# Building the adjacency matrix from two packed groups of edges, with the in-degrees as an extra column, and starting the first aggregation by row tiles

### What is the reference?

```python
x  = x + _L0_gnn_ref(_layernorm(x), edge_index, W_l, b_l, W_r, gamma, beta)

def _L0_gnn_ref(x, edge_index, W_l, b_l, W_r, gamma, beta):
    src, dst = edge_index[0], edge_index[1]
    agg = segment_sum(x[src], dst, n)              # sum over the in-edges
    cnt = segment_sum(ones(E), dst, n)             # in-degree
    mean_agg = agg / maximum(cnt, 1.0)[:, None]
    h = mean_agg @ W_l.T + b_l + x @ W_r.T
    ...                                            # batch norm over the nodes, gamma, beta
    return relu(h) + x
```

### Which lines change?

- `PACK` becomes 6144 and there are two groups of ten rounds. Counts stay within 2^24 because each packed sum starts from -BELOW_ZERO: the first tile of a group has a 126th one-hot row with that value.
- The one-hot for the source tiles is read 127 columns wide (`RD`); column 625 is all ones. So the products and `AT` have two more rows, and the last row of the last row tile (k = 4) holds the in-degree of every node.
- ACT reads the first group's banks once (`low0`) and derives `high0` from it in SBUF. DVE rounds `high0` and takes it off `low0`, in single pieces between rounds of one-hots. POOL no longer takes part.
- The layer norm's statistics are taken by DVE between rounds; ACT writes the normalised rows `XN` (line 1715). x + XN is done after the aggregation.
- After the last group, tile by tile in the order 4, 0, 1, 2, 3: ACT reads the bank (`high1`), PE adds `low0` to the bank by a product with the identity (line 1214), DVE rounds `high1` and writes both halves of one row tile of `AT`.
- In-degrees: five small PE products take the degree row into 125 by 5 (line 1218), DVE computes on 5 columns, ACT scales the identity with them (line 1729), and PE spreads them over all partitions (line 1232). The first aggregation group's five products (`gather`) stand between these steps.
- POOL's constants: nine before the edges, two soon after, and the other 14 after the aggregation. PE runs `keep(7, 2)` first. SP issues the load of x ahead of the fill of `slots_in`.
- In a later stage the five degree products, three DVE instructions and POOL's wait for them are gone (they are done here).

```diff
-PACK = 4096
+PACK = 6144
+HALFWAY = ROUNDS // 2
+EDGE_GROUPS = ((0, HALFWAY), (HALFWAY, ROUNDS))
+RD = R + 2
+        TURN_ORDER = (4, 0, 1, 2, 3)
+        EDGE_BANK = (tuple(range(T)), (6, 7, 0, 1, 5))
+        AGG_BANK = (4, 0, 1, 2, 3, 7, 5, 6)
+        EARLY_CONSTS = 9
@@ SP
             sp.dma_start(idxi, A["edges"]).then_inc(S("ld_idx"), 16)
-            sp.wait_ge(S("fill"), 1)
+            sp.dma_start(X[:], A["x"]).then_inc(S("ld_x"), 16)
+            sp.wait_ge(S("consts"), 2)
@@ POOL
-            for g in range(2):
-                pool.wait_ge(S("edge_vec"), EDGE_PREP + g + 1)
-                c(pool.tensor_tensor(sums[g], sums[g], quot[g], ALU.subtract))
-            c.sync()
-            c(pool.tensor_tensor(quot[0], quot[0], quot[1], ALU.add))
-            c(pool.tensor_tensor(sums[0], sums[0], sums[1], ALU.add))
             ln(0)
+            power(dinvr[:], degr[:], T, S("deg_vec"), 2)
+            pool.wait_ge(S("agg_done"), 8)
+            later_consts()
@@ PE
+            pe.wait_ge(S("consts"), 1)
+            keep(7, 2)
...
+            turn_tile(0)
+            turn_tile(1)
+            for i, k in enumerate(TURN_ORDER):
+                pe.wait_ge(S("cnt_a"), 2 * T + i + 1)
+                pe.matmul(bank[0:RD, EDGE_BANK[1][k], 0:NH], ident[0:RD, 0:RD], low0[:, k], start=False, stop=True,
+                          skip_group_check=True).then_inc(S("edge_pe"), 1)
+            pe.wait_ge(S("adj"), 2)
+            for t in range(T):
+                mm = pe.matmul(bank[0:R, 5, t:t + 1], ATD[:, 4, t * R:(t + 1) * R], ident[0:RD, RD - 1:RD], start=True, stop=True)
+            gather(0, 4)
+            pe.wait_ge(S("adj"), 4)
+            gather(0, 0)
+            turn_tile(2)
...
+            pe.wait_ge(S("rcnt"), T)
+            for t in range(T):
+                mm = pe.matmul(bank[:, 5 if t < 4 else 6, t % 4 * R:(t % 4 + 1) * R], ones[0:R, :], rcntd[:, t], start=(t % 4 == 0),
+                               stop=(t in (3, 4)), skip_group_check=True)
+            pe.wait_ge(S("adj"), 10)
+            gather(0, 3)
+            for j in range(1, len(GROUPS)):
...
+                for k in TURN_ORDER:
+                    gather(j, k)
@@ ACT
+            for k in range(T):
...
+                act.activation(low0[:, k], bank[0:RD, EDGE_BANK[0][k], 0:NH], ACT.Identity, bias=below[0:RD, 0:1]).then_inc(S("cnt_a"), 1)
+            for k in range(T):
+                act.activation(high0[:, k], low0[:, k], ACT.Identity, scale=1 / PACK, bias=below[0:RD, 4:5]).then_inc(S("cnt_a"), 1)
+            for t in range(T):
+                act.activation(XN[:, t], X[:, t], ACT.Identity, scale=rstd[0:R, t:t + 1], bias=shift0[:, t:t + 1]).then_inc(S("x0"), 1)
+            for i, k in enumerate(TURN_ORDER):
+                act.wait_ge(S("edge_pe"), T + i)
+                act.activation(high1[:, k], bank[0:RD, EDGE_BANK[1][k], 0:NH], ACT.Copy, scale=1 / PACK).then_inc(S("cnt_a"), 1)
@@ DVE
-            dve.wait_ge(S("consts"), CONSTS)
+            dve.wait_ge(S("consts"), 3)
...
+            rounds(1, 4)
+            dve.wait_ge(S("ld_x"), 16)
+            c(dve.bn_stats(st[0:R, 0], X[:, 0]))
+            rounds(4, 6)
...
+            rounds(12, 14)
+            edges(dve.tensor_scalar(high0, high0, ROUNDER, ROUNDER, ALU.add, ALU.subtract))
...
+            rounds(14, 16)
+            lows(0, 2)
+            rounds(16, 18)
+            lows(2, 4)
+            rounds(18, 19)
+            lows(4, 5)
+            rounds(19, 20)
...
+                dve.scalar_tensor_tensor(out=ATD[:, k, NH:N], in0=high1[:, k, 0:N - NH], scalar=float(2 * WHOLE), in1=high0[:, k, 0:N - NH],
+                                         op0=ALU.add, op1=ALU.add).then_inc(S("adj"), 1)
+                dve.wait_ge(S("edge_pe"), 2 * T + i)
+                dve.scalar_tensor_tensor(out=ATD[:, k, 0:NH], in0=high1[:, k], scalar=-float(PACK), in1=bank[0:RD, EDGE_BANK[1][k], 0:NH],
+                                         op0=ALU.mult, op1=ALU.add).then_inc(S("adj"), 1)
```

More of the change, by code:

```diff
@@ L1170, in _ @@
                     edge_tile(g, s, 8 * (hi - 1) + 2 * s + 2, last=(s == 3))
-            pe.wait_ge(S("consts"), CONSTS)
-            pe.wait_ge(S("edge_vec"), EDGE_PREP + 6)
-            for i, (lo, hi) in enumerate(HALVES):
-                for k in range(T):
-                    mm = pe.matmul(bank[:, 5 + i, 0:hi - lo], ones[0:R, :], AT[:, k, lo:hi], start=(k == 0), stop=(k == T - 1))
-                mm.then_inc(S("deg_pe"), 1)
-            ln_to_feats(0)
-            feats_ready(0)
-            pe.wait_ge(S("deg_vec"), 4)
@@ L1181, in _ @@
-            for j, (m, lo, hi) in enumerate(GROUPS):
-                if j == 5:
-                    pe.wait_ge(S("xw_done"), 2)
-                for k in range(T):
-                    mm = pe.matmul(bank[:, j, 0:hi - lo], XN[:, k, m * P:(m + 1) * P], AT[:, k, lo:hi], start=(k == 0), stop=(k == T - 1))
-                mm.then_inc(S("agg_full"), 1)
+            pe.wait_ge(S("consts"), EARLY_CONSTS + 2)
+            turn_tile(0)
+            turn_tile(1)
+            pe.wait_ge(S("edge_vec"), EDGE_PREP + 1 + T)
@@ L1215, in _ @@
             pe.wait_ge(S("msk_act"), 2 * T)
-            for t in range(T):
-                mm = pe.matmul(bank[0:R, 7, t:t + 1], degrow[:, t * R:(t + 1) * R], ones[0:1, 0:1], start=True, stop=True)
-            mm.then_inc(S("deg_pe"), 1)
             ln_to_feats(2)
@@ new lines, in _ @@
+            turned_tile(0)
+            turned_tile(1)
+            act.wait_ge(S("deg_vec"), 5)
+            for t in range(T):
+                act.activation(rcntd[:, t], ident[0:R, 0:R], ACT.Copy, scale=rcnt[:, t:t + 1]).then_inc(S("rcnt"), 1)
+            turned_tile(2)
+            turned_tile(3)
+            turned_tile(4)
+            act.wait_ge(S("deg_pe"), 2)
+            for b, lo, hi in ((5, 0, 4 * R), (6, 4 * R, N)):
+                act.activation(rcntb[:, lo:hi], bank[:, b, 0:hi - lo], ACT.Copy).then_inc(S("rcnt"), 1)
@@ L2297, in _ @@
                         one_hots(s, lambda at: bass.ds(i * 4 + (at + s), 1))
[L2298 to L2299 removed]
+            c = Chain(dve, S("ln_vec"), LN[0])
+            for s in range(4):
+                one_hots(s, lambda at: slice(at + s, at + s + 1))
+            rounds(1, 4)
             dve.wait_ge(S("ld_x"), 16)
[L2301 to L2304 removed]
@@ new lines, in _ @@
+            rounds(4, 6)
+            c(dve.bn_stats(st[0:R, 1], X[:, 1]))
+            rounds(6, 8)
+            c(dve.bn_stats(st[0:R, 2], X[:, 2]))
+            rounds(8, 10)
+            c(dve.bn_stats(st[0:R, 3], X[:, 3]))
+            rounds(10, 12)
+            c(dve.bn_stats(st[0:R, 4], X[:, 4]))
+            moments(c)
+            rounds(12, 14)
+            edges = Chain(dve, S("edge_vec"), EDGE_PREP)
+            dve.wait_ge(S("cnt_a"), 2 * T)
+            edges(dve.tensor_scalar(high0, high0, ROUNDER, ROUNDER, ALU.add, ALU.subtract))
@@ new lines, in _, with lows @@
+            dve.wait_ge(S("pow"), POW["ln0"])
+            c(dve.scalar_tensor_tensor(out=shift0[:], in0=mv[0:R, :, 0], scalar=-1.0, in1=rstd[0:R, :], op0=ALU.mult, op1=ALU.mult))
+            assert c.n == LN[1]
+            edges.sync()
+            def lows(a, b):
+                for k in range(a, b):
+                    edges(dve.scalar_tensor_tensor(out=low0[:, k], in0=high0[:, k], scalar=-float(PACK), in1=low0[:, k],
+                                                   op0=ALU.mult, op1=ALU.add))
@@ L2322, in _ @@
+            dve.wait_ge(S("x0"), 2 * T)
             for c in range(C):
```

293 lines of the change are left out of this document (156 added, 137 removed).

### What did one profiled run look like?

The page is one execution under the profiler, slowest core; times in us unless marked ns, Lnnn a source line. Parts: engine busy times, 40 slices in busy tenths (PEclk is TensorE's granted clock), DMA queues, the critical chain, the costliest instruction groups (busy, mean ns, idle before and its releaser), DMA issues. The chain is left out here.

```text
span 1734.0 us, 26295 instructions
## 1 busy us (share of the span) xinstructions
PE 1624.5 (94%) x8731; PEld 1261.6 (73%) x8731; DVE 1254.5 (72%) x2086; ACT 937.7 (54%) x1592; POOL 296.9 (17%) x266
## 2 busy tenths in 40 slices
PE   7779899999998999889999999998899999999998
PEld 6658676687885788557878856585578888888886
DVE  7972765246574566569999967444589999999998
ACT  1122445433461355127999935431267878878874
POOL 2200553001120012038500120100081000000003
PEclk9889898999999999999999999999999999999999
DMA  9001000003100000224783150002235509945003
GB/s 300 40 0 49 1 1 1 13 1 134 50 2 30 8 1 2 97 62 150 252 310 140 50 204 1 0 1 101 118 84 227 239 18 373 364 195 236 18 24 95
DMA packets 42175, 173.08 MB, mean 100 GB/s; under 512 B 10187, under 2 KB 10440, under 8 KB 26617
## 3 DMA queue, kind: packets, MB, share of 16 engines
q1 hardware_dynamic: 28678, 153.68, 23.5%
q0 software_dynamic: 8960, 10.29, 2.2%
q10 hardware_dynamic: 4464, 8.13, 1.2%
HBM read 275.47 MB, written 19.25 MB: 170 GB/s over the span
## 5 line engine op out<-in xcount | busy, mean ns | idle before, releaser
L676 POOL DMA_INDIRECT sb_W<-slots_out,sb_slus x20 | 31.5, 1576 | 543.6 <-DMA slots_out<-sb_rC 538.1
L1436 ACT ACTIVATE sb_rF<-sb_rF,sb_nmx 125x625 f32<-125x625 f32 (+4 forms) x120 | 89.5, 746 | 45.0 <-DVE sb_nmx L1940 44.9
L758 PE MATMUL bank<-sb_ones 128*128 128x512 f32 x216 | 99.7, 611 | 7.8 <-DVE sb_rC L2454 6.3
L622 POOL TENSOR_TENSOR sb_rstd<-sb_ve,sb_half 125x5 f32<-125x5 f32 (+1 forms) x17 | 18.9, 1114 | 511.1 <-DVE sb_ve L1861 253.6
L367 DVE TENSOR_TENSOR sb_rA_r<-sb_W,sb_rA_r 128x1024 fp32r<-128x1024 f32 x68 | 83.2, 1224 | 12.2 <-ACT sb_rA_r L1535 12.0
L1940 DVE CUSTOM_DVE_ANT_0 sb_rF<-bank,sb_rG 125x625 f32<-125x625 f32 x80 | 61.5, 807 | 36.1 <-PE bank L850 35.2
L367 DVE TENSOR_TENSOR sb_rB_r<-sb_W,sb_rB_r 128x1024 fp32r<-128x1024 f32 x68 | 83.6, 1229 | 0.0
L367 DVE TENSOR_TENSOR sb_XT_r<-sb_W,sb_XT_r 128x1024 fp32r<-128x1024 f32 x68 | 83.1, 1223 | 0.0
L1159 PE MATMUL bank<-sb_rA 125*125 125x313 bf16 x400 | 61.9, 320 | 21.5 <-DVE sb_rA L2280 18.3
L1535 ACT ACTIVATE sb_rA_r<-sb_W 128x1024 fp32r<-128x1024 f32 x68 | 71.6, 1053 | 19.0 <-DMA sb_W<-in_w_m 16.4
L758 PEld LDWEIGHTS bank<-sb_ones 128*128 128x128 f32 x216 | 41.0, 196 | 56.0 <-issue 47.9
(11 more groups left out here) (524 smaller groups left out, 4878.7 us busy)
## 6 DMA issues: line engine op xcount, KB each, us to landing
sb_W<-in_w_m SPq DMA_DIRECT2D x204, 1024.0 KB
sb_rDE<-in_w_m SPq DMA_DIRECT2D x17, 1024.0 KB
sb_rC<-slots_in SPq DMA_DIRECT2D x33, 256.0 KB, 2.7
sb_W<-in_w_g SPq DMA_DIRECT2D x8, 1024.0 KB, 4.9
slots_out<-sb_rC ACTq DMA_DIRECT2D x31, 256.0 KB, 2.1
slots_in<-sb_rC SPq DMA_DIRECT2D x1, 4608.0 KB, 14.9
sb_W<-in_w_a SPq DMA_DIRECT2D x4, 1024.0 KB, 30.6
sb_W<-in_w_m SPq DMA_DIRECT2D x2, 2048.0 KB, 18.9
```

The costliest lines, as they stand in the source:

```text
L622: pool.tensor_tensor(dst, src, half8[0:src.shape[0], :].broadcast_to([src.shape[0], k]), ALU.pow).then_inc(S("pow"), 1)
L676: pool.indirect_dma_start(out=G[r][k][:, t], out_offset=None, in_=YS[0:P * KEPT[r]], in_offset=bass.IndirectOffsetOnAxis(ap=slus[:, k, t:t ...
L758: pe.matmul(bank[:, b, :], ones[:], ones[:, 0:1].broadcast_to([P, D]), start=True, stop=True)
L1436: act.activation(SM[:, s % 4, 0:kn], SM[:, s % 4, 0:kn], ACT.Exp, scale=-1.0, bias=nmx[:, s:s + 1], accum_out=dens[:, s:s + 1]).then_inc(S ...
```

### How long did it take before?

| | |
|---|---|
| runs | 1740.13, 1736.2, 1738.83 us, median 1738.83 |
| the profiled execution | span 1734.0 us from the first to the last instruction; no time beside the span is given for it |
| busy, share of the span | PE 94%, DVE 72%, ACT 54%, POOL 17% |
| PE in the slices of 43 us | first slice 7, second 7, third 7, fourth 9 tenths busy |
| granted clock in the same slices | 9, 8, 8, 9 tenths |

### What happened to the run time?

Run time went down by 2.6%.

| | before | after |
|---|---|---|
| median of four runs | 1738.20 us (1736.2 to 1740.13) | 1692.83 us (1690.6 to 1694.99) |
| profiled execution, its span | 1734.0 us | 1693.2 us |
| granted clock over the span | 0.975 | 0.987 |

The ratio is 0.974, interval 0.9718 to 0.9762. 45.4 us are gone. The first of the four runs after (1694.99) is the profiled one: its time is 1.8 us above its span.

A forecast was written before the change was run, and what follows sets the result against it. PE was taken to bound nearly all of the span, with DVE's one-hots held up by POOL in the edge phase. 4.0 + 18.6 + 14.9 = 37.5 us off 1734.0 gives 1696.5, plus 4.8 makes 1701.3; range 1696 to 1714.

The forecast's parts named there:

- Start, 4.0 earlier: Kernel start: DVE waits for three constants only, so PE's first tile comes 4.0 us earlier, between 2 and 4.5.
- Edge phase, 18.6 less: One-hot products of 80 tiles: 55.7 us against 74.3 before, no big POOL instructions stopping DVE; 18.6 us less.
- DVE is the bound: Rival, edge phase: DVE's load of 52.3 against PE's 53.4 leaves little room; 4 us more, 1705; chance 15%.
- Tail, 14.9 less: From the last one-hot product to line 1198: 30.1 us against 45.0, 14.9 us less.
- The three together: Start, edge phase and tail summed: 4.0 + 18.6 + 14.9 = 37.5 us less.
- Holes and their clock: Edge phase before: POOL's wide subtractions stop DVE; PE waits 9.2 us in such holes, granted clock 0.63 after them.
- half clock in the tail: Rival, first 11 us after the last one-hot product: PE at 1.2 GHz, 8 to 9 us more, 1710; chance 20%.
- Sum: Whole kernel: profiled span 1734.0 less 37.5 becomes 1696.5; plus 4.8 for the median gives 1701.3.
- The median of the runs is 4.8 us above the span: Whole kernel: offset of 4.8 us added to the predicted span 1696.5 to get the median.
- Later: Attention stage: masks start up to 3.9 us sooner, but PE is full with projections; gain nothing, at most 0.5 us.
- The test that I had named: From line 1255 to the end: prediction wrong if the distance isn't the 1605.6 us of before within 2.

The follow-up runs named there:

- consts_all: Changed kernel with all 25 POOL constants made before the edges and DVE waiting for them; 1697.92 us, ratio 0.9771.
- serial: Changed kernel with degree products waiting for all of `AT` and DVE computing degrees behind all five row tiles; 1699.77 us, ratio 0.9786.
- pool_wide: Changed kernel plus four wide POOL subtractions, each in two pieces, on unread data during the edge phase; 1704.08 us, ratio 0.9799.
- before_nopool: Kernel before with POOL's wide subtractions and additions cut to one column, leaving the unpacking incomplete; 1720.66 us, ratio 0.9896.
- before_again: Kernel before run once more without an edit; 1738.90 us, ratio 1.0007.
- before_keep: Kernel before with three idle PE products around the attention stage's transposes; 1737.74 us, ratio 1.0003.
- before_delay3: Kernel before with three idle PE products ahead of line 1198; 1739.12 us, ratio 1.0009.
- before_deg_early: Kernel before with degree products, their DVE instructions and POOL's power moved from the attention stage to ahead of line 1198; 1733.78 us, ratio 0.9984.
- after_again: Changed kernel run once more without an edit; 1692.39 us, ratio 0.9743.
- deg_back: Changed kernel with five degree products, three DVE instructions and POOL's power put back into the attention stage, early products kept; 1699.35 us, ratio 0.9785.
- table: Changed kernel with an idle ACT activation ahead of the edge phase to load ACT's table early; 1692.53 us, ratio 0.9735.
- delay2: Changed kernel with two idle PE products ahead of line 1255; 1693.80 us, ratio 0.975.

### Why was the prediction right in its stage and too high in its time?

- *Start, 4.0 earlier.* Measured 3.8: PE's first tile at 5.30 instead of 9.06. consts_all puts the whole start at 5 us.
- *Edge phase, 18.6 less.* From 5.30 to 61.88 it took 56.6, not 55.7: 17.7 less. PE's waits for one-hots were 1.1 instead of 0.5. The group change cost 1.02 (1.2 foreseen). POOL's power stopped no one-hot, where I had allowed for one. The rival "DVE is the bound" was nearly right: DVE was busy 14.73 of 15 us at 41 to 56, but PE 14.71.
- *Tail, 14.9 less.* It took 28.7 instead of 30.1: 16.3 less. The products came out as sized (1.02, 2.81, 1.15, 1.28 against 0.9, 2.7, 1.2, 1.1), and the 1.0 of waits did not come.
- *The three together.* 37.5 foreseen, 37.8 measured at line 1255 in the profiled pair. The start gained 0.2 and the edge phase 0.9 less than foreseen, and the tail 1.4 more; that they nearly cancel is luck. consts_all, serial and pool_wide speak for its reaching the end.
- *Holes and their clock.* before_nopool and pool_wide confirm, in either direction, that POOL's running stopped DVE and through it PE: 14.2 us at line 1198 and 11.6 us at line 1255.
- *A reading that was wrong.* Against "half clock in the tail" I wrote that behind the waits at the changes of group "the pace stayed at 0.67". Behind the first of these, 1.88 us, it did not; the busy table of before has there:

```profile
35.00:37.00 2.00, 2.00 (x9) 1.77 (x8) 0.76 (x3) 0.24 (x1) 0.00 (x0) 0.50 1.07 446
```

In before_again, before_keep and before_delay3 the clock is 1.00 from 31 to 41 us, with the same waits. So this was no argument against the rival; it stayed away for the reason that serial shows.

**The steps that failed.** First, the last line of "Sum": *"The median of the runs is 4.8 us above the span"*. It was taken from one profiled execution, and it measures 1.8 after and 2.2 in before_again: 3.0 too much. The profiled execution after was moreover 2.2 longer than its median. Together that is 5.2 of the missed 8.5 us.

Second, "Later": *"at nothing, at most 0.5"*. It measured 3.0 in the profiled pair (the other 0.3 is the stage), and 3.9 in the attention stage itself. I looked at the earlier trace rows, 190 to 215 us, where PE is full and the wait is POOL's, and not at the 14 us ahead of it, where five degree products and twenty transposes stood on PE's path at a clock of 0.55. The degree products alone were 1.2 us there, and they are in the list of what the change removes. The clock part, 2.7, comes back in before_nopool too, without any edit in that stage. The test that I had named, a distance of 1605.6 within 2, failed with 1602.6.

Either step alone, put right by its 3.0, would have moved the range's low end to 1693.0, still 0.2 above the time; both together put it at 1690.

**What stands behind the first step.** The two profiled spans differ by 40.8, the two medians by 45.4. The 4.6 between them say that the gain of a usual execution is larger than that of the profiled pair. The traces show where part of it lies. Line 1198, or what stands in its place, starts at 128.41 us in before, the earliest of five traces in which nothing ahead of it was edited: 129.29 in before_again, 129.75 in before_delay3, 129.76 in before_keep, 135.45 in before_deg_early. Line 1255, or the idle products in its place, starts at 89.78 to 90.92 in the five such traces of the kernel after. The mean distance is 40.3, not 37.8. With 3.9 in the attention stage that is about 44 us, beside 45.4 between the medians of the first runs and 43.2 against before on the chip of after_again. So the holes of before cost in a usual execution more clock than in the one that I read, and my sum, which carried that execution's shortness over to the kernel after with the 4.8, could not see it. Five traces of each are few, and one of them makes much of the mean.

**What stays open.** Why the clock in the attention stage falls less after a shorter edge phase. In before the traces show it as one effect with the degree products (transposes at 2.35 by either edit), while the medians are too wide to add to this. Whether the degree products are harmless in after isn't shown: deg_back costs 7 us in the median and nothing in its profiled execution. A profile of one of its long executions would tell, and I had none.

### What carries over to other kernels?

When a profile is turned into a forecast of the median, the offset between the two has to come from several executions, or the range has to hold the spread of executions (here 2.4 us, in table, to 12.5 us, in the 23 runs of before beside before_deg_early). When a change takes instructions off the bounding engine in a later stage, price them by the rows right where they stood, with the granted clock of that stretch: here they ran 1.5 to 1.9 times as long as at full clock. And a wait of TensorE is not worth only its length: one of 2.3 us went with a loss of 6.1. How much the clock adds differs between executions, so one trace doesn't price it.

### What did the runs show of the hardware?

- Not every POOL instruction stops a one-hot for its time: a power of 1.32 us on five columns stopped none (0.39 and 0.36 beside it), a subtraction of 1565 columns stopped it for 3.52. Width and operation differ together here, so which of them counts isn't shown. In pool_wide, at 50 us, one one-hot of each pair waited out one POOL instruction (1.93, then 0.38, then 1.12); at 25 us both of a pair did (2.06 and 1.17). That the same work in shorter POOL instructions would cost less is a guess from this, not tried.
- Executions of one kernel differ with their granted clock. In before, the 23 spans beside before_again go against their clocks with a correlation of -0.86, in deg_back with -0.96: 0.007 of clock was 9 us. In groups of five runs it is not always so clear (-0.23 in delay2, 0.20 in consts_all).
- Five one-column fp32 products, recorded as ten, take 1.15 us at full clock (0.23 each) and 1.71 in serial. An aggregation product with 375 columns takes about 0.64, by the 1.70 ns a column of the earlier trace rows: the small ones cost far more than their columns.
